# The first input projection as three fp32r passes instead of plain float32

## The chip, the cores and the metric

The kernel runs on one Trainium2 chip, on all 8 of its NeuronCores at once. Each core works on one sequence of the batch of eight, alone: there is no traffic between cores. The metric is device microseconds of the slowest core. The kernel before takes 101.49 us (median of 3 runs, 101.42 to 101.96).

Names of engines in the profile: PE is TensorE's matmuls, PEld its weight loads, DVE is VectorE, ACT is ScalarE, POOL is GpSimd, SP is SyncE, which here only issues transfers.

## The reference, cut to what matters

A sequence x has 1024 tokens of 256 features. It is normalised, and two branches are added to it.

```python
xn = layernorm(x)                                   # (1024, 256) for each sequence
# branch 1, width 384
u = xn @ Wi.T;  gate = xn @ Wg.T
y = causal_depthwise_conv(u, 4 taps) + conv_b
ig = sigmoid(y @ lru_Wi.T + bi);  rg = sigmoid(y @ lru_Wg.T + bg)
alpha = exp(-8 * softplus(lam) * rg)
xb = sqrt(1 - alpha**2 + 1e-6) * ig * y
h[t] = alpha[t] * h[t-1] + xb[t]
out1 = (gelu(gate) * h) @ Wo.T
# branch 2, width 256; prev is the token before, zero ahead of the first
xk = prev + mu_k * (xn - prev);  xr = prev + mu_r * (xn - prev)
out2 = sigmoid(xr @ W_r.T) * (relu(xk @ W_k.T)**2 @ W_v.T)
result = x + out1 + out2
```

## The kernel before, in words

**Tiling.** A core takes its 1024 tokens in two groups, A and B, of 512. Features stand on the 128 partitions, tokens along the free dimension: 256 features are two blocks of 128 (index k), 384 are three (index c). Group A is loaded, normalised and transposed in two halves of 256 tokens, so that work can start on the first half.

**Order.** Nothing schedules the program: each engine has a list of operations written out by hand, and semaphores tie the lists. An engine takes its list strictly in order, so a wait holds back all that stands behind it. The lists are at the end of each engine's block (TensorE from L463, ScalarE from L581, VectorE from L757).

**Front of group A.** VectorE computes mean and variance of a half (`statistics`, `variance`), ScalarE the square root (`deviation`), VectorE normalises into `xn`. TensorE transposes a half into PSUM (`transpose_half`), and ScalarE copies it out to `xt` in SBUF, one block k after the other (`take_xt_half`, L506). TensorE projects the half to u with Wi (`project_u_half`, L287 through the helper `mm`), in plain float32, straight from the loaded weight: 3 products of 128x256 for each k, 12 in all for both halves. A plain float32 product shows as two records in the trace.

**W_k and W_r.** VectorE takes differences of neighbouring tokens when a half of `xt` is there (`difference`, L689) and mixes them to `xk` and `xr` (`mix`, L696). TensorE multiplies these in plain float32 (`project_k`, `project_r`): 4 products of 128x512 each.

**Three passes.** The other projections (Wg, lru_Wi, lru_Wg, and Wi for group B) use fp32r. Operand and weight are each split in a rounded part (`_hi`, written by ScalarE or VectorE as fp32r) and the rest (`_lo`, a subtraction on VectorE); three products, hi with hi, lo weight with hi, hi weight with lo, are added up in PSUM. For Wi the weight is split late, on ScalarE at 29.42 us and on VectorE at 30.82 us, for group B. For `xt` of group A ScalarE rounds the whole group after u is taken (`round_xt_A`, L511), and VectorE subtracts (`split_xt`, L680).

**After the front.** VectorE makes the four taps of the convolution (`tap`, L715) from u, which ScalarE copies out of PSUM (`take_u`, L523 and L526), splits the weight of the gate (`split_weight("Wg")`, L673) and rounds y. GpSimd works out a softplus of three columns and, behind it, the reciprocal deviation of group B. TensorE runs the gate, the input gate, the transposes of group B, the recurrence gate, and then the same for group B, to the output.

**Transfers** are issued by SyncE in one row: both halves of x for group A, then Wi (into the tile z of group B, so it is called `z<-weights`), the parameters, W_k, Wg, W_r and the rest.

**Keeping TensorE at work.** Ten products of the identity (`keep_warm(WARM_UP)`) run ahead of the first transposes, and two (`KEEP_WARM`) behind them.

Of the kernel before, what the change touches and what calls it, by code (L numbers as in the profile page):

```python
# [23 lines left out]
KEEP_WARM = 2  # L24
# [34 lines left out]
def hawk_rwkv_block(nc: bass.Bass, x: bass.AP, x_t: bass.AP, weights: bass.AP, params: bass.AP, out_t: bass.AP, D, H):  # L59
# [20 lines left out]
    with ExitStack() as ctx:  # L80
# [126 lines left out]
        XT_A, XT_B = 2 * KD, 2 * KD + 1  # L207
# [77 lines left out]
        def _(pe):  # L285
# [46 lines left out]
            def project_u_half(n, k):  # L332

                t = half_tokens[n]
                pe.wait_ge(xt_taken, n * KD + k + 1)
                for c in range(KH):
                    e = mm(psA[:, c, t], full_weight("Wi", k, c * P, (c + 1) * P), xt[:, k, 1 + t.start:1 + t.stop],
                           start=(k == 0), stop=(k == KD - 1))
                    if k == KD - 1 and n == 1:
                        e.then_inc(u_ready[c], 1)  # L340

            def project_u_B():
                pe.wait_ge(w_lo_ready["Wi"], 1)
                pe.wait_ge(xt_hi_ready, 2)
                for c in range(KH):
                    pe.wait_ge(ig_taken[c], 1)
                    product(u_psum[B][:, c, :], "Wi", c, xt_hi, xt_lo, xt_lo_ready if c == 0 else None, 2
                            ).then_inc(u_ready[c], 1)

            def project_gate(g):  # L350
                if g == A:
                    pe.wait_ge(w_lo_ready["Wg"], 1)
                    pe.wait_ge(xt_hi_ready, 1)
                for c in range(KH):
                    if g == A:
                        pe.wait_ge(u_taken[c], 1)
                    else:
                        pe.wait_ge(rg_taken[c], 1)
                    last = product(gate_psum[g][:, c, :], "Wg", c, xt_hi, xt_lo, xt_lo_ready if c == 0 else None,
                                   g + 1)  # L360
                last.then_inc(gate_ready, 1)

            def project_k(g):
                if g == A:
                    pe.wait_ge(w_loaded["W_k"], 16)
                    pe.wait_ge(xt_taken, KD)
# [124 lines left out]
        def _(act):  # L491
# [17 lines left out]
            def round_xt_A():  # L509
                act.wait_ge(xt_taken, XT_A)  # L510
                nc.scalar.activation(xt_hi[:, :, :], xt[:, :, 1:1 + T], ACT.Copy).then_inc(xt_hi_ready, 1)  # L511

            def take_xt_B():
                act.wait_ge(xt_ready, XT_B)
# [69 lines left out]
            take_xt_half(0, 0)  # L584
# [347 lines left out]
```

## Time and profile before

| | us |
|---|---|
| median of 3 runs | 101.49 |
| the profiled execution | 101.4 |
| its span, slowest core (core 4) | 99.6 |
| spans of the eight cores | 98.9 to 99.6 |
| TensorE busy in the span | 94.3 (95%) |
| VectorE busy | 63.1 (63%) |
| ScalarE busy | 56.9 (57%) |
| GpSimd busy | 16.7 (17%) |

The span runs from a core's first instruction to its last. The device time of the same execution is 1.8 us longer than it. On all cores the mean granted clock is 0.830 to 0.835 of full speed. The chain of waits goes back from the last instruction to what released it, step by step; what stands in it set the end, what does not stand in it was hidden. A row of a timeline gives the start of an operation, its length, and in brackets the idle time before it with what ended that. A length includes filling and draining of the engine, so that two operations in a row can overlap by some tens of nanoseconds; the distance between starts (the pitch) is what one more of them costs. The chain is on DMA to 7.66 us, mostly on ScalarE and VectorE from 10.8 to 22.98 us, and on TensorE without a break from 23.02 to 96.3 us.

### The profile page before, as it was taken

The numbers are of one execution on the slowest core, as the hardware profiler recorded it, in microseconds if no ns is written. First come the engines' busy times: TensorE is split into PE (matmuls) and PEld (weight loads), VectorE is DVE, ScalarE is ACT, GpSimd is POOL, SyncE is SP. The second block draws the span as 40 slices with busy tenths as digits, with TensorE's granted clock in tenths as the row PEclk, the third lists the DMA queues.
The fourth block names the chain that finished last, engine by engine and source line by source line (L and its number), as shares of the span: only waits on it lengthen the run. The fifth ranks groups of instructions, "written<-read, shape, count | busy, mean of one in ns | idle before, by whom it ended". The sixth has DMA issues, their size and how long they took to land.

```text
span 99.6 us, 897 instructions; the slowest of 8 cores (98.9 to 99.6 us)
## 1 busy us (share of the span) xinstructions
PE 94.3 (95%) x298; PEld 63.3 (64%) x298; DVE 63.1 (63%) x108; ACT 56.9 (57%) x76; POOL 16.7 (17%) x29
## 2 busy tenths in 40 slices
PE   3999899999999999999999999999999999999960
PEld 3998774436888888888548888888634443444310
DVE  0476399999997377943899999700029963912230
ACT  5130679987677487668899290898499730000000
POOL 3000003899987500000000000000000000000000
PEclk9999988888888888888888888888888888888887
DMA  2978999300000033000000000000000000022023
GB/s 62 231 174 300 358 298 359 118 0 3 7 0 0 0 72 138 3 0 0 0 0 0 7 0 0 0 0 0 0 0 0 0 0 0 0 105 81 25 105 105
DMA packets 3140, 6.36 MB, mean 64 GB/s; under 512 B 448, under 2 KB 704, under 8 KB 3136
## 3 DMA queue, kind: packets, MB, share of 16 engines
q1 hardware_dynamic: 3136, 6.31, 20.0%
q8 instruction: 2, 0.03, 0.1%
q14 instruction: 2, 0.02, 0.1%
HBM read 5.26 MB, written 1.05 MB: 63 GB/s over the span
## 4 chain that ended last, share of the span: by engine, by line
PE 77%; DVE 12%; DMA 6%; SPq 1%; ACT 1%; issue 0%; DVEq 0%
PE psA L287 31%; PE psB L287 27%; PE psB L459 6%; PE psC L459 6%; DMA z<-weights 6%; DVE y L715 5%; PE psC L287 4%; DVE xk L696 1%; DVE xr L696 1%; DVE xt_lo L680 1%; PE psC L328 1%; DVE w_lo L673 1%; SPq L259 1%; DVE xr L689 1%; ACT xt L506 1%; DVE acc L745 0%
## 5 line engine op out<-in xcount | busy, mean ns | idle before, releaser
L715 DVE SCALAR_TENSOR_TENSOR y<-u,par,y 128x512 f32<-128x512 f32 x18 | 12.6, 747 | 3.6 <-ACT y L526 3.6
L579 ACT ACT_TABLE_LOAD x9 | 11.5, 1283 | 0.9 <-PEq L924 0.7
L866 POOL TENSOR_SCALAR sp<-sp 128x3 f32<-128x3 f32 x6 | 9.3, 1558 | 0.5
L827 DVE TENSOR_TENSOR a<-a,y 128x512 f32<-128x512 f32 x3 | 1.9, 692 | 9.9 <-ACT a L574 9.9
L287 PE MATMUL psA<-y_hi,w_hi 128*128 128x512 f32 x18 | 7.9, 439 | 0.0
L287 PE MATMUL psA<-y_hi,w_lo 128*128 128x512 f32 x18 | 7.8, 433 | 0.0
L287 PE MATMUL psB<-ident 128*128 128x128 f32 x24 | 5.4, 413 | 1.5 <-POOL minus_half L878 1.5
L287 PE MATMUL psA<-xt,z 128*128 128x256 f32 x24 | 6.1, 408 | 0.4 <-ACT xt L506 0.3
L459 PE MATMUL psB<-z,w_full 128*128 128x512 f32 x12 | 6.5, 699 | 0.0
L459 PE MATMUL psC<-z,w_full 128*128 128x512 f32 x12 | 6.5, 699 | 0.0
L287 PEld LDWEIGHTS psB<-ident 128*128 128x128 f32 x24 | 5.1, 323 | 1.5 <-POOL minus_half L878 1.5
L287 PE MATMUL psA<-xt_hi,w_hi 128*128 128x512 f32 x12 | 5.8, 484 | 0.1
L287 PE MATMUL psA<-y_lo,w_hi 128*128 128x512 f32 x18 | 5.7, 433 | 0.0
L287 PEld LDWEIGHTS psA<-xt,z 128*128 128x128 f32 x24 | 4.6, 200 | 1.4 <-ACT xt L506 0.5
L287 PE MATMUL psB<-y_hi,w_lo 128*128 128x512 f32 x18 | 5.4, 433 | 0.0
L287 PE MATMUL psB<-y_hi,w_hi 128*128 128x512 f32 x18 | 5.4, 433 | 0.0
L287 PE MATMUL psA<-xt_hi,w_lo 128*128 128x512 f32 x12 | 5.2, 433 | 0.0
L287 PE MATMUL psB<-y_lo,w_hi 128*128 128x512 f32 x18 | 5.1, 433 | 0.0
L564 ACT ACTIVATE alpha<-a,half_c 128x512 f32<-128x512 f32 x6 | 4.9, 816 | 0.2
L459 PEld LDWEIGHTS psB<-z,w_full 128*128 128x128 f32 x12 | 2.7, 223 | 3.6 <-issue 3.6
L459 PEld LDWEIGHTS psC<-z,w_full 128*128 128x128 f32 x12 | 2.7, 222 | 3.6 <-issue 3.6
L535 ACT ACTIVATE z<-psA 128x1536 f32<-128x1536 f32 x2 | 2.9, 1454 | 3.3 <-PE psA L287 3.3
(112 smaller groups left out, 188.5 us busy)
## 6 DMA issues: line engine op xcount, KB each, us to landing
x_in<-x SPq DMA_DIRECT2D x4, 256.0 KB, 6.6
x_in<-x_t SPq DMA_DIRECT2D x2, 512.0 KB, 7.4
z<-weights SPq DMA_DIRECT2D x2, 384.0 KB, 6.5
w_full<-weights SPq DMA_DIRECT2D x3, 256.0 KB, 7.5
out_t<-acc SPq DMA_DIRECT2D x3, 256.0 KB, 2.2
a<-weights SPq DMA_DIRECT2D x1, 576.0 KB, 8.7
hb<-weights SPq DMA_DIRECT2D x1, 576.0 KB, 10.4
w_full<-weights SPq DMA_DIRECT2D x1, 384.0 KB, 10.6
```

The source lines that it names most:

```text
L259: sp_eng.dma_start(x_in[g][:, half_tiles[n], :], x_halves[2 * g + n]).then_inc(x_loaded[g][n], 16)
L287: return nc.tensor.matmul(dst, lhs, rhs, start=start, stop=stop)
L328: last = nc.tensor.transpose(xt_psum[2][:, k, j * P:(j + 1) * P], xn[:, j, k * P:(k + 1) * P], ident[:, :])
L459: e = nc.tensor.matmul(v_psum[g][:, c, :], full_weight("Wo", k, c * P, (c + 1) * P), z[g][:, k, :], start=False, stop=(k == K - 1), skip_g ...
L506: nc.scalar.activation(xt[:, k, 1 + t.start:1 + t.stop], xt_psum[n][:, k, t], ACT.Copy).then_inc(xt_taken, 1)
L535: nc.scalar.activation(z[g][:, :, :], gate_psum[g][:, :, :], ACT.Gelu).then_inc(gate_taken, 1)
L564: nc.scalar.activation(alpha[g][:, c, :], a2[g][:, c, :], ACT.Exp, scale=half_c[:, c:c + 1], bias=half_c[:, c:c + 1]).then_inc(alpha_ready, 1)
L579: nc.scalar.activation(table_probe[:, 1 + n:2 + n], table_probe[:, 0:1], function)
L696: e = V.scalar_tensor_tensor(out=dst[:, k, :], in0=xr[:, k, :], scalar=pcol(mu, k), in1=xt[:, k, before], op0=ALU.mult, op1=ALU.add)
L715: V.scalar_tensor_tensor(out=y[:, c, :], in0=u[:, c, at:at + T], scalar=pcol("conv_w", c * TAPS + n), in1=y[:, c, :], op0=ALU.mult, op1=AL ...
L827: V.tensor_tensor(a2[B][:, c, :], a2[B][:, c, :], y[:, c, :], ALU.mult).then_inc(by_ready[c], 1)
L866: after(G.tensor_scalar(sp[:, 6, :], sp[:, 6, :], 1.0 / (2 * n + 1), None, ALU.add))
```

## The change

u of group A is no longer computed in plain float32 but in three fp32r passes, for each half of 256 tokens: rounded weight with rounded input, rest of the weight with rounded input, rounded weight with rest of the input, 6 products of 128x256 each. What is needed for it moves forward in the lists:

- ScalarE rounds Wi (`round_weight("Wi")`) behind the first deviation, ahead of the copies out of PSUM and of the second deviation. Out of PSUM it writes `xt_hi` for each k (`take_xt_high`), and then `xt` for both k at once (`take_xt`). It rounds Wg ahead of the table load and of `take_u`; `round_xt_A` and the late rounding of Wi go.
- VectorE splits Wi right behind the normalising of the second half, then splits `xt` in halves (`split_xt(0, ...)`, `split_xt(1, ...)`), each ahead of the difference of that half. The old `split_xt(A)` and the late `split_weight("Wi")` go.
- TensorE runs the transposes of the second half between the second and the third pass of the first half. `KEEP_WARM` is now 3 products of the identity where 2 were, and one more between the first two passes of the first half. W_k and W_r stand behind u as before.

```diff
@@ tensor engine
-            def project_u_half(n, k):
+            def project_u_half(n, after_first=None):
 
                 t = half_tokens[n]
-                pe.wait_ge(xt_taken, n * KD + k + 1)
-                for c in range(KH):
-                    e = mm(psA[:, c, t], full_weight("Wi", k, c * P, (c + 1) * P), xt[:, k, 1 + t.start:1 + t.stop],
-                           start=(k == 0), stop=(k == KD - 1))
-                    if k == KD - 1 and n == 1:
-                        e.then_inc(u_ready[c], 1)
+
+                def passes(tile, rhs, k, start=False, stop=False):
+                    for c in range(KH):
+                        e = mm(psA[:, c, t], weight(tile, "Wi", k, c * P, (c + 1) * P), rhs[:, k, t],
+                               start=start, stop=stop)
+                        if stop and n == 1:
+                            e.then_inc(u_ready[c], 1)
+
+                if n == 0:
+                    pe.wait_ge(w_hi_ready["Wi"], 1)
+                for k in range(KD):
+                    pe.wait_ge(xt_hi_ready, XT_STEP[n] + k + 1)
+                    passes(w_hi, xt_hi, k, start=(k == 0))
+                if n == 0:
+                    keep_warm(KEEP_WARM[1])
+                    pe.wait_ge(w_lo_ready["Wi"], 1)
+                for k in range(KD):
+                    passes(w_lo, xt_hi, k)
+                if after_first:
+                    after_first()
+                pe.wait_ge(xt_lo_ready, n + 1)
+                for k in range(KD):
+                    passes(w_hi, xt_lo, k, stop=(k == KD - 1))
...
             transpose_half(0)
-            keep_warm(KEEP_WARM)
-            pe.wait_ge(w_loaded["Wi"], 16)
-            for k in range(KD):
-                project_u_half(0, k)
-            transpose_half(1)
-            for k in range(KD):
-                project_u_half(1, k)
+            keep_warm(KEEP_WARM[0])
+            project_u_half(0, lambda: transpose_half(1))
+            project_u_half(1)
             project_k(A)
             project_r(A)
             project_gate(A)
...
@@ scalar engine
-            def take_xt_half(n, k):
+            def take_xt_high(n, k):
 
                 t = half_tokens[n]
-                act.wait_ge(xt_ready, n * KD + k + 1)
-                nc.scalar.activation(xt[:, k, 1 + t.start:1 + t.stop], xt_psum[n][:, k, t], ACT.Copy
+                act.wait_ge(xt_ready, XT_STEP[n] + k + 1)
+                nc.scalar.activation(xt_hi[:, k, t], xt_psum[n][:, k, t], ACT.Copy).then_inc(xt_hi_ready, 1)
+
+            def take_xt(n):
+                t = half_tokens[n]
+                nc.scalar.activation(xt[:, :, 1 + t.start:1 + t.stop], xt_psum[n][:, 0:KD, t], ACT.Copy
                                      ).then_inc(xt_taken, 1)
...
@@ vector engine
-            def split_xt(g):
-                dve.wait_ge(xt_hi_ready, g + 1)
-                if g == B:
-                    dve.wait_ge(xt_taken, XT_B)
-                V.tensor_tensor(xt_lo[:, :, :], xt[:, :, 1 + g * T:1 + (g + 1) * T], xt_hi[:, :, :].bitcast(F32),
+            def split_xt(chunk, t):
+                dve.wait_ge(xt_taken, chunk + 1)
+                at = 1 + (chunk == 2) * T
+                V.tensor_tensor(xt_lo[:, :, t], xt[:, :, at + t.start:at + t.stop], xt_hi[:, :, t].bitcast(F32),
                                 ALU.subtract).then_inc(xt_lo_ready, 1)
...
             normalise(1, A, second)
+            split_weight("Wi")
+            split_xt(0, half_tokens[0])
             dve.wait_ge(halo_ready, 2)
-            difference(KD, 0, HT)
+            difference(1, 0, HT)
...
             V.tensor_scalar(half_bg[:, :], pcol("bg", 0, KH), 0.5, None, ALU.mult).then_inc(bias_ready, 1)
+            split_xt(1, half_tokens[1])
             difference(XT_A, HT, HT)
             mix_k(A)
             mix_r(A)
...
-            split_xt(A)
             tap(A, 1, 2)
...
-            split_weight("Wi")
             normalise(2, B, every)
```

The three pieces below show the instructions themselves. First ScalarE, from its first deviation (`std`) to the first copy of u. `psC` holds the transposed first half, `psB` the second, and `z` is where the raw Wi and Wg lie. Before:

```order
L499 ACTIVATE std<-mean_var,eps_bias 128x2 [waits var_ready]
L506 ACTIVATE xt<-psC 128x256 [waits xt_ready]
L499 ACTIVATE std<-mean_var,eps_bias 128x2 [waits var_ready]
L506 ACTIVATE xt<-psC 128x256 [waits xt_ready]
L506 ACTIVATE xt<-psB 128x256 [waits xt_ready] x2
L579 ACT_TABLE_LOAD
```

Now:

```order
L510 ACTIVATE std<-mean_var,eps_bias 128x2 [waits var_ready]
L505 ACTIVATE w_hi<-z 128x768 [waits w_loaded_Wi]
L517 ACTIVATE xt_hi<-psC 128x256 [waits xt_ready]
L510 ACTIVATE std<-mean_var,eps_bias 128x2 [waits var_ready]
L517 ACTIVATE xt_hi<-psC 128x256 [waits xt_ready]
L521 ACTIVATE xt<-psC 128x2x256
L517 ACTIVATE xt_hi<-psB 128x256 [waits xt_ready] x2
L521 ACTIVATE xt<-psB 128x2x256
L505 ACTIVATE w_hi<-z 128x768 [waits w_loaded_Wg]
L590 ACT_TABLE_LOAD
```

The rounding of Wi stands ahead of the second deviation, each half has one copy more, and the rounding of Wg stands ahead of the table load.

VectorE, from the normalising of the second half to the mixes. `w_lo` is here the rest of Wi. Before:

```order
L667 TENSOR_SCALAR xn<-x_in,mean_var,rstd 128x256 x2
L689 TENSOR_TENSOR xr<-xt 128x2x256
L769 SCALAR_TENSOR_TENSOR sp<-par 128x3
L770 TENSOR_SCALAR half_bi<-par 128x3
L771 TENSOR_SCALAR half_bg<-par 128x3
L689 TENSOR_TENSOR xr<-xt 128x2x256
L696 SCALAR_TENSOR_TENSOR xk<-xr,par,xt 128x512 x2
```

Now:

```order
L679 TENSOR_SCALAR xn<-x_in,mean_var,rstd 128x256 x2
L685 TENSOR_TENSOR w_lo<-z,w_hi 128x768
L691 TENSOR_TENSOR xt_lo<-xt,xt_hi 128x2x256
L700 TENSOR_TENSOR xr<-xt 128x2x256
L782 SCALAR_TENSOR_TENSOR sp<-par 128x3
L783 TENSOR_SCALAR half_bi<-par 128x3
L784 TENSOR_SCALAR half_bg<-par 128x3
L691 TENSOR_TENSOR xt_lo<-xt,xt_hi 128x2x256
L700 TENSOR_TENSOR xr<-xt 128x2x256
L707 SCALAR_TENSOR_TENSOR xk<-xr,par,xt 128x512 x2
```

Three subtractions came in ahead of `xk`, one of them between the second half of `xt` and its difference.

TensorE, from the first transposes (`psC<-ident,xn`) to W_k. Before:

```order
L319 MATMUL psC<-ident,xn 128x128 x4
L287 MATMUL psB<-ident 128x128 x2
L287 MATMUL psA<-xt,z 128x256 x6
L319 MATMUL psB<-ident,xn 128x128 x4
L287 MATMUL psA<-xt,z 128x256 x6
L287 MATMUL psC<-xk,w_full 128x512 x4
```

Now:

```order
L320 MATMUL psC<-ident,xn 128x128 x4
L288 MATMUL psB<-ident 128x128 x3
L288 MATMUL psA<-xt_hi,w_hi 128x256 x6
L288 MATMUL psB<-ident 128x128
L288 MATMUL psA<-xt_hi,w_lo 128x256 x6
L320 MATMUL psB<-ident,xn 128x128 x4
L288 MATMUL psA<-xt_lo,w_hi 128x256 x6
L288 MATMUL psA<-xt_hi,w_hi 128x256 x6
L288 MATMUL psA<-xt_hi,w_lo 128x256 x6
L288 MATMUL psA<-xt_lo,w_hi 128x256 x6
L288 MATMUL psC<-xk,w_full 128x512 x4
```

12 plain products became 36 fp32r products, and the second transposes now stand behind 12 of these and an identity product.

## Rows read from the trace of the kernel before

**Rows 1.** The chain of waits of the slowest core: start us, length us, what ended last.
```profile
1.63 6.03 DMA z<-weights
7.71 2.86 PE psA L287 x12
...
10.82 0.67 ACT xt L506 x2
...
11.51 0.70 DVE xr L689
...
12.24 1.42 DVE xk L696 x2
13.65 1.32 DVE xr L696 x2
...
20.30 1.14 DVE xt_lo L680
...
22.10 0.88 DVE w_lo L673
...
23.02 5.02 PE psA L287 x18
28.04 7.09 PE psB L287 x27
...
96.35 0.42 DVE acc L745
```

**Rows 2.** TensorE's timeline: start us, length us (its modelled end included), operation, [idle before].
```profile
1.52 4.64 PE L287 MATMUL psB<-ident 128*128 128x128 f32 x20 [1.52 <-POOL minus_half L878]
...
10.40 0.60 PE L319 MATMUL psB<-ident,xn 128*128 128x128 f32 x4
11.26 3.28 PE L287 MATMUL psA<-xt,z 128*128 128x256 f32 x12 [0.26 <-ACT xt L506]
14.36 4.38 PE L287 MATMUL psC<-xk,w_full 128*128 128x512 f32 x8
18.56 4.38 PE L287 MATMUL psB<-xr,w_full 128*128 128x512 f32 x8
```

**Rows 3.** ScalarE's timeline, the same columns.
```profile
6.91 0.29 ACT L499 ACTIVATE std<-mean_var,eps_bias 128x2 f32<-128x2 f32 x1
7.09 0.37 ACT L506 ACTIVATE xt<-psC 128x256 f32<-128x256 f32 x1
...
12.90 0.19 ACT L591 ACTIVATE sp<-sp 128x3 f32<-128x3 f32 x1
13.59 0.60 ACT L523 ACTIVATE u<-psA 128x512 f32<-128x512 f32 x1 [0.50 <-PE psA L287]
14.08 0.77 ACT L526 ACTIVATE y<-psA,par 128x512 f32<-128x512 f32 x1
...
17.97 0.87 ACT L494 ACTIVATE w_hi<-z 128x768 fp32r<-128x768 f32 x1
```

**Rows 4.** VectorE's timeline, the same columns.
```profile
7.22 0.17 DVE L664 RECIPROCAL rstd<-std 128x2 f32<-128x2 f32 x1 [0.62 <-ACT std L499]
7.42 0.74 DVE L667 TENSOR_SCALAR xn<-x_in,mean_var,rstd 128x256 f32<-128x256 f32 x2
...
30.82 0.95 DVE L673 TENSOR_TENSOR w_lo<-z,w_hi 128x768 fp32r<-128x768 f32 x1
33.90 1.39 DVE L667 TENSOR_SCALAR xn<-x_in,mean_var,rstd 128x256 f32<-128x256 f32 x4 [2.12 <-POOL rstd L885]
```

**Rows 5.** Stretches of the slowest core: busy us (instructions) by engine, granted TensorE clock, DMA.
```profile
11.00:12.00 1.00, 0.74 (x3) 0.68 (x4) 0.49 (x1) 0.98 (x3) 0.00 (x0) 1.00 0.95 346
12.00:13.00 1.00, 1.00 (x5) 0.87 (x4) 0.96 (x3) 0.99 (x3) 0.00 (x0) 0.82 0.99 295
```

**Rows 6.** TensorE's timeline on core 1.
```profile
6.44 0.66 PE L319 MATMUL psC<-ident,xn 128*128 128x128 f32 x4 [1.01 <-DVE xn L667]
```

**Rows 7.** Groups of weight loads: line, engine, tile, shapes, count | busy us, mean ns | idle before.
```profile
L287 PEld LDWEIGHTS psA<-xt_hi,w_lo 128*128 128x128 f32 x12 | 2.6, 219 | 0.7 <-issue 0.3
```

More of the change, by code:

```diff
@@ L23 @@
 WARM_UP = 10
-KEEP_WARM = 2
+KEEP_WARM = (3, 1)
 LOG1P_TERMS = 7
@@ L206, in hawk_rwkv_block @@
         xn_ready = sem("xn_ready")
-        XT_A, XT_B = 2 * KD, 2 * KD + 1
+        XT_A, XT_B = 2, 3
+        XT_STEP = (0, KD, 2 * KD)
         xt_ready = sem("xt_ready")
@@ L330, in transpose_B @@
                 last.then_inc(xt_ready, 1)
-            def project_u_half(n, k):
+            def project_u_half(n, after_first=None):
                 t = half_tokens[n]
-                pe.wait_ge(xt_taken, n * KD + k + 1)
-                for c in range(KH):
-                    e = mm(psA[:, c, t], full_weight("Wi", k, c * P, (c + 1) * P), xt[:, k, 1 + t.start:1 + t.stop],
-                           start=(k == 0), stop=(k == KD - 1))
-                    if k == KD - 1 and n == 1:
-                        e.then_inc(u_ready[c], 1)
+                def passes(tile, rhs, k, start=False, stop=False):
[19 more added lines that the diff above has]
+                    passes(w_hi, xt_lo, k, stop=(k == KD - 1))
             def project_u_B():
-                pe.wait_ge(w_lo_ready["Wi"], 1)
-                pe.wait_ge(xt_hi_ready, 2)
+                pe.wait_ge(xt_hi_ready, XT_STEP[2] + 1)
                 for c in range(KH):
                     pe.wait_ge(ig_taken[c], 1)
-                    product(u_psum[B][:, c, :], "Wi", c, xt_hi, xt_lo, xt_lo_ready if c == 0 else None, 2
+                    product(u_psum[B][:, c, :], "Wi", c, xt_hi, xt_lo, xt_lo_ready if c == 0 else None, 3
                             ).then_inc(u_ready[c], 1)
@@ L358, in project_gate @@
                         pe.wait_ge(rg_taken[c], 1)
-                    last = product(gate_psum[g][:, c, :], "Wg", c, xt_hi, xt_lo, xt_lo_ready if c == 0 else None,
-                                   g + 1)
+                    last = product(gate_psum[g][:, c, :], "Wg", c, xt_hi, xt_lo)
                 last.then_inc(gate_ready, 1)
@@ L365, in project_k @@
                     pe.wait_ge(w_loaded["W_k"], 16)
-                    pe.wait_ge(xt_taken, KD)
+                    pe.wait_ge(xt_taken, 1)
                 else:
@@ L583, in _ @@
             deviation(0)
-            take_xt_half(0, 0)
+            round_weight("Wi")
+            take_xt_high(0, 0)
             deviation(1)
-            take_xt_half(0, 1)
+            take_xt_high(0, 1)
+            take_xt(0)
             for k in range(KD):
-                take_xt_half(1, k)
+                take_xt_high(1, k)
+            take_xt(1)
+            round_weight("Wg")
             preload_table(ACT.Exp, 1)
@@ L795, in _ @@
             V.tensor_scalar(std[:, :], mean_var[:, :, 1], EPS, None, ALU.add).then_inc(std_ready, 1)
[L796 removed]
             normalise(2, B, every)
             input_gated_A()
[L799 removed]
+            split_xt(2, slice(0, T))
             difference(XT_B, T, T)
```

10 lines of the change are left out of this document (1 added, 9 removed).

## The prediction, made before the changed kernel had run

> **What bounds the kernel now.** I read the chain of waits first, then the timelines of three engines up to 36 us, then the granted clock. In the chain [rows 1] the reader is to see three stretches. Up to 7.66 us it is the transfer of Wi (1.63 + 6.03). From there TensorE makes the first half of u, then ScalarE copies the second transposed half out, and from 11.51 to 22.98 us everything hangs on VectorE. From 23.02 us to the last step at 96.35 TensorE is never released by anybody else: the rest is one solid TensorE run of 73.3 us. So a change at the front is worth exactly what it does to the moment at which the gate's products start, 23.02 us now, provided that nothing behind runs dry.
>
> Who holds the gate? Two arms arrive almost together. VectorE's rest of Wg is ready at 22.98 us [rows 1]. TensorE runs u's second half from 11.26, W_k from 14.36, W_r from 18.56 [rows 2]; the pitch of W_k is 18.56 - 14.36 = 4.20 us, so W_r is through at 22.76. TensorE is thus only 0.2 us ahead of VectorE, and both arms must get shorter for a gain. Its own arm begins with the copies out of PSUM, 10.82 + 0.67 = 11.49 us [rows 1]; `xk` is ready at 12.24 + 1.42 = 13.66 us, 0.7 us before TensorE asks for it at 14.36.
>
> **What the change takes away.** An fp32r product of 512 columns costs 7.09/27 = 0.263 us [rows 1], so one of 256 columns should cost 0.131 at the granted clock of 0.81. A plain product of 256 columns costs (14.36 - 11.26)/6 = 0.52 us [rows 2]; three passes 0.39. For 12 products that is 6.2 us against 4.7: TensorE does 1.5 us less work. At full clock (granted 1.00 up to 12 us, [rows 5]) a pass is 0.131 x 0.81 = 0.107 us. That gain counts only if the passes don't have to wait. They do.
>
> **What it adds on the path, step by step** (slowest core).
> 1. ScalarE now waits for Wi, 7.66 us, and rounds it. The same operation took 0.87 us [rows 3], so 7.70 to 8.57. Behind it in ScalarE's list are the first copy and the second deviation. Lengths overlap by up to 0.1 us (the row at 6.91 has 0.29, and the next starts at 7.09), so the copy starts at 8.50. Two copies take 0.67, one 0.37, hence 0.3 for the first; the deviation runs 8.8 to 9.08 us. It ran at 6.91 before.
> 2. VectorE, which waits for that deviation, needs 0.20 to the normalising and 0.74 for it [rows 4]: ready at 10.04, where it was 8.16. The rest of Wi takes 0.95 [rows 4], 9.97 to 10.92.
> 3. TensorE has done its first pass (inputs at 8.9 and 9.34, six products) by 9.7 us and the identity product behind it. The second pass starts at 10.95 and takes 6 x 0.107 = 0.64: the transposes start at 11.6, where they started at 10.40 [rows 2].
> 4. The first copy of the second half comes 0.42 us after their start (10.40 to 10.82): 12.02. Two copies 0.67, then the new copy of both blocks as `xt`, 0.60 like the other one of 512 columns [rows 3], less the overlap: 13.2 us, against 11.49. That is 1.7 us late.
> 5. VectorE: the split of the second half, 0.61 by pitch (a subtraction of the size of `xr`'s 0.70, [rows 1]), the difference 0.70, the mix 1.42: `xk` is ready at 13.2 + 0.02 + 0.61 + 0.72 + 1.42 = 15.97 us, against 13.66.
> 6. TensorE's u: after the transposes the third pass of the first half, then 18 products from 12.7 us at 0.131, the end at 15.06; with full clock 14.6. The third pass of the second half needs its split at 13.9 and starts at 14.3, no wait. So u itself ends 0.3 to 0.7 us later than now although it is less work, and then TensorE stands idle to 16.0 us for `xk`. That wait is new. Behind it in TensorE's list stand W_k, W_r and the gate, and everything else waits for TensorE.
> 7. W_k and W_r take 8.40 us: 24.4 us. VectorE's arm: from the end of the mixes (13.65 + 1.32 = 14.97) to the rest of Wg (22.98) lay 8.01 us, of which the split of `xt`, 1.14, is gone [rows 1]. Mixes end at 15.97 + 1.32 = 17.29; plus 6.87 gives 24.16. The gate starts at 24.4 instead of 23.02.
>
> **Sum: +1.4 us.** The profiled execution took 101.4 us, 0.1 below the median of the runs shown, so the forecast is 102.8 us.
>
> **What I cost at nothing, and its cover.** The third and fourth identity products: ten cost 4.64 us [rows 2], 0.46 each at the low clock level; one lies in TensorE's wait before 8.9 us, one in that before 10.95; without the cover 0.2 to 0.46 each. Rounding Wg before `take_u`: ScalarE goes from 13.2 through 0.8 of rounding and the 1.6 us that lay between 11.49 and 13.09 (table load and exponential, [rows 3]) to u at 15.6; the first u is out of PSUM after 0.60 + 0.77 less overlap, at 16.8, and VectorE wants it at 17.29. Cover 0.5 us; beyond it VectorE's arm pays in full, but has 0.25 us to spare itself. GpSimd's softplus begins some 2.2 us later; its last product feeds the normalising of group B, which starts at 33.90 after 2.12 us of waiting for GpSimd [rows 4]. The transposes of group B follow the 45 products of the gate and the input gate: 24.4 + 18 x 0.263 + 7.09 = 36.2 us. GpSimd may be 1.9 us late before this costs; part of its delay is taken back, since its operations stretch only while VectorE works without pause, which now ends about 1.2 us later and not 2.2. The late rounding and splitting of Wi lay in idle time of their engines: removing them gains nothing.
>
> **Bounds.** No row shows an fp32r product of 256 columns. From below it is 0.107. From above it is the weight load: a load lasts 0.219 us [rows 7], and if loads could not overlap, a pass would cost that. But four transposes with four loads took 0.60 us in all [rows 2], 0.15 each with the drain, so I take the column count. No row shows a copy of 2 blocks of 256 columns: between 0.60 and twice 0.37 = 0.74. The split in halves lies between 0.61 and 0.70. Together that is 102.5 to 103.2 around the forecast.
>
> **The rivals.**
> *The low clock level, slower still.* TensorE now idles three times: up to 8.9 us, 9.9 to 10.95, 15.06 to 16.0. The identity products at the start ran at 0.23 us a record [rows 2], the level of 1.2 GHz. If it falls back there, the second pass costs 0.64 more and the transposes 0.2: 103.6; if it stays there up to 16 us, u ends at 18.0 and the forecast becomes 104.8. Against it: core 1 idled 1.01 us and ran its transposes right after in 0.66 [rows 6], the fast pace. 13%.
>
> *Weight loads set the pace, slower still.* At 0.219 a pass the transposes come at 12.3 and the 24 products after them end at 18.1 us in place of 16.0: 104.9. 5%.
>
> *VectorE is not late.* If the subtractions or the copy were cheaper than their rows, `xk` could only gain the 0.9 us of idle: W_k at 15.06, 102.1, or 101.7 with full clock to the end of u. 9%.
>
> *The reduced clock comes later: faster.* The granted clock fell from 1.00 to 0.82 at 12 us [rows 5], 4.6 us after TensorE began its fast dense run. Now the front is thinner. If the same 4.6 us count from the dense run at 16.0, it falls at 20.6: W_k and W_r gain 4.6 x 0.23 = 1.06, but VectorE still holds the gate until 24.16, and 0.25 of it is left: 102.55. From 24.16 on each microsecond at full clock gives 0.23. Break-even needs (24.16 - 23.02)/0.23 = 5.0 us more, a fall after 29.1 us; at 33 us the time would be 100.5. For it: the front has pauses. Against it: TensorE is still active for over half of 9 to 15 us on all cores at once, and the fall came early before. 8%, of which 5 beyond break-even by over 0.5 us.
> The Trainium skill, TensorE: Matmul & The Clock Gate, Part 1, says that a peak-current limiter takes a die to 13/16 of the clock some microseconds after a third core on it starts dense matmuls. The 0.82 of [rows 5] agrees with 13/16; by that rule a thinner front defers the fall, and the sum would be between 102.8 and the 100.5 above.
>
> **How the numbers follow.** Forecast with its bounds 65%, low level 13, weight loads 5, VectorE not late 9, later fall 8. What a measurement of this kernel can tell from no change is about 0.5%, that is 101.0 to 102.0 us. Slower: 65 + 13 + 5, 4 of the 9 and 1 of the 8, 88 in 100 less 2 for small errors of several terms: 0.86. Same: 0.09. Faster: 0.05. The range goes from 101.9, the case where VectorE is not late, to 103.9, the milder case of the low level; the likeliest case's own range is 102.5 to 103.2.
>
> **What would show it.** In the changed profile: the second deviation starting behind `w_hi<-z` near 8.8 us; second transposes near 11.6; `xk` ready near 16.0 with TensorE idle before W_k and VectorE as its releaser; the gate starting near 24.4 with no wait of over 0.3 us for Wg's rest; no new wait behind; 36 passes with pitches of 0.107 to 0.131. I am wrong if W_k starts before 15 us, if the clock is 1.00 beyond 20 us, or if a pass costs about 0.2.

## The result, and the profile after

The changed kernel takes 92.19 us (median of 4 runs, 91.59 to 92.5), the kernel before 101.45 us in the same measurement. The ratio is 0.906, with a 95% interval of 0.900 to 0.913. The forecast was 102.8 us, with a range of 101.9 to 103.9. It was wrong in sign and by 10.6 us.

The granted clock of TensorE tells why. Of the kernel before all cores stood at 0.830 to 0.835 of full speed. Of the changed kernel (span and mean granted clock of a core):

```profile
core 0: 89.6 us, clock 0.996
core 4: 89.6 us, clock 1.000
core 6: 90.3 us, clock 0.978
core 7: 90.7 us, clock 0.976
```

The stretches of core 4, the slowest core before, show that the fall of [rows 5] is not there at all (columns as there):

```profile
0.00:12.00 12.00, 8.30 (x50) 7.92 (x51) 6.19 (x22) 4.11 (x9) 0.84 (x10) 1.00 0.78 222
12.00:24.00 12.00, 9.78 (x40) 5.43 (x38) 10.91 (x21) 10.84 (x18) 4.89 (x8) 1.00 0.52 174
24.00:60.00 36.00, 35.98 (x154) 28.23 (x155) 31.01 (x49) 27.95 (x35) 6.85 (x12) 1.00 0.05 15
60.00:90.00 30.00, 26.36 (x74) 13.55 (x72) 15.07 (x20) 13.59 (x18) 0.00 (x0) 1.00 0.09 35
```

Here is the chain of waits of that core (start, length, what ended last):

```profile
7.33 0.84 ACT w_hi L505
...
9.51 0.96 DVE w_lo L685
...
10.51 0.97 PE psA L288 x6
...
12.40 0.50 ACT xt L521
...
12.92 0.69 DVE xt_lo L691
13.62 0.61 DVE xr L700
...
14.25 1.42 DVE xk L707 x2
...
23.09 0.88 DVE w_lo L685
...
24.02 4.47 PE psA L288 x18
28.49 6.14 PE psB L288 x27
...
65.76 3.43 PE psB L288 x8
...
86.40 0.42 DVE acc L756
```

And its TensorE timeline:

```profile
8.58 0.99 PE L288 MATMUL psA<-xt_hi,w_hi 128*128 128x256 f32 x6 [1.46 <-ACT xt_hi L517]
...
11.32 0.60 PE L320 MATMUL psB<-ident,xn 128*128 128x128 f32 x4
...
12.47 0.84 PE L288 MATMUL psA<-xt_hi,w_hi 128*128 128x256 f32 x6
13.15 0.84 PE L288 MATMUL psA<-xt_hi,w_lo 128*128 128x256 f32 x6
...
15.81 3.67 PE L288 MATMUL psC<-xk,w_full 128*128 128x512 f32 x8 [1.14 <-DVE xk L707]
...
24.02 0.50 PE L288 MATMUL psA<-xt_hi,w_hi 128*128 128x512 f32 x1 [1.10 <-DVE w_lo L685]
```

The reader is to see two things. First, the front really became slower: the gate starts at 24.02 us instead of 23.02 [rows 1], and in front of it TensorE idles 1.14 us for `xk` and 1.10 for the rest of Wg. Second, from there to the last step lie 86.40 - 24.02 = 62.4 us instead of 96.35 - 23.02 = 73.3. No TensorE instruction went from that part; they got shorter. 27 fp32r products took 7.09 us and take 6.14, eight records of plain products took 4.20 us by pitch [rows 2] and take 3.43. So on core 4: +1.0 us of front, -10.95 us behind, -10.0 in span (99.6 to 89.6).

| core 4, us | before | forecast | after |
|---|---|---|---|
| Wi there | 7.66 | 7.66 | 7.30 |
| second transposes start | 10.40 | 11.6 | 11.32 |
| `xt` out of PSUM | 11.49 | 13.2 | 12.90 |
| `xk` ready | 13.66 | 15.97 | 15.66 |
| gate starts | 23.02 | 24.4 | 24.02 |
| gate to last step | 73.3 | 73.3 | 62.4 |

### The profile page after: what moved, and what is told of

It reads as the page before. It is cut to its first block, busy times and chain, and to the rows that moved or that the text cites. A ratio compares the mean times of both kernels' runs of the same rounds, so it can differ in the third digit from the quotient of the medians.

```text
span 90.7 us, 930 instructions; the slowest of 8 cores (89.1 to 90.7 us)
## 1 busy us (share of the span) xinstructions
PE 81.6 (90%) x314; PEld 56.2 (62%) x314; DVE 63.2 (70%) x109; ACT 56.7 (63%) x77; POOL 12.6 (14%) x29
## 4 chain that ended last, share of the span: by engine, by line
PE 71%; DVE 14%; DMA 7%; ACT 2%; SPq 1%; issue 1%; DVEq 0%
PE psA L288 28%; PE psB L288 26%; DMA z<-weights 7%; DVE y L726 6%; PE psB L474 6%; PE psC L474 6%; PE psC L288 4%; DVE w_lo L685 2%; DVE xk L707 2%; DVE xr L707 1%; PE psC L329 1%; PE psB L320 1%; ACT w_hi L505 1%; SPq L260 1%; DVE xt_lo L691 1%; ACT xt_hi L517 1%
## 5 line engine op out<-in xcount | busy, mean ns | idle before, releaser
L590 ACT ACT_TABLE_LOAD x9 | 11.5, 1283 | 0.9 <-PEq L936 0.7
L288 PE MATMUL psA<-xt_hi,w_hi 128*128 128x256 f32 (+1 forms) x24 | 7.3, 375 | 2.7 <-ACT xt_hi L517 1.6
L288 PE MATMUL psA<-xt_hi,w_lo 128*128 128x256 f32 (+1 forms) x24 | 7.0, 365 | 0.7 <-DVE w_lo L685 0.7
L288 PEld LDWEIGHTS psA<-xt_hi,w_hi 128*128 128x128 f32 x24 | 4.1, 204 | 4.4 <-DVE w_lo L685 1.9
L288 PE MATMUL psA<-xt_lo,w_hi 128*128 128x256 f32 (+1 forms) x24 | 6.3, 378 | 0.0
L474 PE MATMUL psC<-z,w_full 128*128 128x512 f32 x12 | 5.3, 592 | 0.0
L474 PE MATMUL psB<-z,w_full 128*128 128x512 f32 x12 | 5.3, 592 | 0.0
L288 PEld LDWEIGHTS psA<-xt_hi,w_lo 128*128 128x128 f32 x24 | 4.1, 207 | 1.6 <-DVE w_lo L685 0.9
L663 DVE BATCH_NORM_STATS2 stats<-x_in 128x6 f32<-128x256 f32 x8 | 2.9, 413 | 2.7 <-DMA x_in<-x 2.7
L288 PEld LDWEIGHTS psA<-xt_lo,w_hi 128*128 128x128 f32 x24 | 4.4, 224 | 0.5
L878 POOL TENSOR_SCALAR sp<-sp 128x3 f32<-128x3 f32 x6 | 4.4, 732 | 0.5
```

The costliest lines, as they stand in the source:

```text
L288: return nc.tensor.matmul(dst, lhs, rhs, start=start, stop=stop)
L474: e = nc.tensor.matmul(v_psum[g][:, c, :], full_weight("Wo", k, c * P, (c + 1) * P), z[g][:, k, :], start=False, stop=(k == K - 1), skip_g ...
L590: nc.scalar.activation(table_probe[:, 1 + n:2 + n], table_probe[:, 0:1], function)
L663: e = V.bn_stats(stats[:, j, :], x_in[g][:, j, :])
L878: after(G.tensor_scalar(sp[:, 6, :], sp[:, 6, :], 1.0 / (2 * n + 1), None, ALU.add))
```

## The experiments

What had to be explained was not the front but the clock. The recorded clocks of all cores in all runs gave a first fact: a core falls to 0.81 together with one neighbour. Cores 0 and 1, 2 and 3, 4 and 5, 6 and 7 go in pairs. A pair counts here as fallen when the mean clock of both cores is below 0.9. Of the kernel before, 56 of 68 pairs fell in the 17 executions with recorded clocks (h0 included), at least one in each, so the slowest core was a fallen one in every run. Cores of pairs that did not fall ended at 89.0 to 91.4 us, median 89.9, and in the changed kernel (0 of 16 pairs fell) at 88.4 to 90.7, median 89.6. So at the same clock the two kernels are equal within half a microsecond. The time of a kernel here is decided by whether any of four pairs falls. Where that was chance, I give the single times.

The share of the kernel before was not the same at all times: 4 of 4 pairs in its profile, 7 of 12 beside e1 to e4, 5 of 8 beside f1 to f4, 14 of 16 beside g1, g2, g5 and h0 (on another chip), 26 of 28 beside i2 to i4. A count is best held against the one taken beside it. Pairs of one execution may also not be independent of each other, so small counts say little. Two pairs with 0.92 to 0.93 on both cores, one of the kernel before (91.4 and 91.2 us) and one of i3 (93.7 and 93.8 us), are not counted as fallen; no trace shows them.

| kernel | pairs fallen | times, us |
|---|---|---|
| before | 56 of 68 | 101.2 to 102.0 |
| changed | 0 of 16 | 91.6 to 92.5 |
| e1, front filled, light products | 0 of 8 | 92.1, 92.2 |
| e2, changed order, plain u | 0 of 8 | 92.7, 94.5 |
| e3, before, pause of 2.3 us and more | 0 of 12 | 97.6 to 98.0 |
| e4, before, no identity products | 0 of 8 | 94.3, 95.1 |
| f1, before, pause under 1 us | 9 of 16 | 101.0 to 101.7 |
| f2, before, 5 identity products | 1 of 12 | 94.2, 94.6, 102.2 |
| f3, before, identity as weight of u | 1 of 8 | 91.7, 100.8 |
| f4, front filled, heavy products | 5 of 8 | 102.8, 103.3 |
| g1, before, 5 us later | 8 of 8 | 106.7, 106.7 |
| g2, before, transfers held | 8 of 8 | 102.3, 102.4 |
| g5, faster order | 2 of 12 | 91.4, 100.5, 100.5 |
| i2, before, pause of 1.5 to 2 us | 2 of 20 | 95.3 to 103.1 |
| i3, before, the same filled | 1 of 12 | 93.4, 93.7, 103.0 |
| i4, faster order, W_k waits | 0 of 16 | 89.8 to 91.3 |

**e1: are the pauses the cause?**

```diff
-KEEP_WARM = (3, 1)
+KEEP_WARM = (10, 1)
...
                     keep_warm(KEEP_WARM[1])
+                    for i in range(8):
+                        mm(psB[:, 2, 0:HT], weight(w_hi, "Wi", i % KD, 0, P), xt_hi[:, i % KD, t], start=True,
+                           stop=True)
```

> The changed kernel with TensorE's two early waits (about 7.3 to 8.9 us and 9.9 to 10.9 us) filled: 10 identity products instead of 3, and 8 fp32r products of real data into an unused bank. Theory A (the granted clock falls to 0.81 when TensorE starts its fast run at the front without pauses, whatever it computes): the clock falls at about 12 us and stays at 0.81, time about 102.8 us. Theory B (the plain float32 products of u bring the fall): clock stays at 1.00, time about 92 us. Theory C (it takes full transfers and full matmuls together): as A.

Measured: 92.1 and 92.2 us. A stretch of core 3:

```profile
7.00:12.00 5.00, 4.68 (x40) 4.52 (x39) 2.95 (x7) 2.06 (x5) 0.00 (x0) 1.00 0.99 322
```

TensorE was busy for 4.68 of 5 us between 7 and 12, and the clock stayed. A busy engine alone does not bring the fall. What Theory B gave for this run came, but e2 is the run that tests it.

**e2: is it the plain products?**

```diff
-                for k in range(KD):
-                    pe.wait_ge(xt_hi_ready, XT_STEP[n] + k + 1)
-                    passes(w_hi, xt_hi, k, start=(k == 0))
+                pe.wait_ge(xt_taken, n + 1)
+                plain(0)
...
                 pe.wait_ge(xt_lo_ready, n + 1)
-                for k in range(KD):
-                    passes(w_hi, xt_lo, k, stop=(k == KD - 1))
+                plain(1)
```

> The changed kernel's order and waits on all engines, but u of group A in 12 plain float32 products again, put where the passes stand. Theory A (pauses at the front keep the clock): clock 1.00, time 92 to 94 us. Theory B (kind of product): the clock falls to 0.81, time about 103 us. Theory C: between, the pauses cover half of the transfers; clock 1.00 is likelier.

Measured: 92.7 and 94.5 us, no pair at 0.81. Core 3:

```profile
7.00:12.00 5.00, 3.14 (x21) 2.76 (x20) 3.43 (x11) 2.60 (x7) 0.00 (x0) 1.00 0.99 304
12.00:24.00 12.00, 10.89 (x34) 5.89 (x33) 11.18 (x20) 10.84 (x17) 5.08 (x9) 1.00 0.51 169
```

So plain products for u, W_k and W_r in one run from 11.5 to 22.5 us are no cause by themselves. Theory B fell. The passes as such are not what the change gained by: with the changed kernel's order and waits, plain products of u, which start at 9.0 to 9.7 us here, keep the clock too.

**e3 and e4: a pause ahead of u, and no warm-up**, both in the kernel before.

```diff
             pe.wait_ge(w_loaded["Wi"], 16)
+            pe.wait_ge(w_loaded["Wg"], 16)
```

> The kernel before, with one edit: u's first product also waits for the transfer of Wg, which puts one pause of about 2.4 us (7.7 to 10.1 us) ahead of u; after it TensorE runs on without a pause. Theory A in the form that one pause at the start of the fast run is enough: clock 1.00, time about 101.4 + 2.4 - 0.19 x 84 = 88 to 91 us. Theory A in the form that the length of the unbroken run counts: the fall comes about 2.4 us later, at 14.5 us, time about 103.5 us. Theory B: the fall comes, 103.5 us. Theory C: transfers run to 17 us, so the fall comes, 103.5 us.

```diff
-            keep_warm(WARM_UP)
             transpose_half(0)
-            keep_warm(KEEP_WARM)
```

> The kernel before without any identity products: TensorE starts with the first transposes at 6 us, at the low clock level. Theory A: the fast run begins later (about 10 us) but is unbroken, so the fall to 0.81 comes by about 15 us and the time is 101.4 plus 1.5 to 3 us for the slow start. If it is the jump in load soon after the start that counts, and the slower start softens it, the clock stays at 1.00 and the time is about 92 us. Theory B: as the first, 103 to 104 us.

Neither fell to 0.81. Both went to the low level of 1.2 GHz (granted 0.50) for spells: in e3 on 7 of 8 cores at the start of u, behind a wait of 2.3 to 4.1 us, and in both between 24 and 33 us on 7 of 8 cores, behind a wait of 2.04 us for the rest of Wg. These spells are part of why they are slower than the changed kernel; in e3 u also starts late. Neither of e3's forms came true, 88 to 91 us or a fall and 103.5: it took 97.6 to 98.0. For e4 Theory A gave a fall, and the softer start gave about 92 us; 94.3 and 95.1 came. In e4 the first half of u ran slowly, in 3.9 to 5.2 us by core, on core 4 in 4.63 us for the records that took 2.86 in the kernel before:

```profile
7.41 4.63 PE L287 MATMUL psA<-xt,z 128*128 128x256 f32 x12
```

So the same real plain products, begun at the same place, did not bring the fall when they ran at the slow pace (0 of 8 pairs, against 7 of 12 beside it).

**f1 and f2: how small a change at the front is enough?**

```diff
-KEEP_WARM = 2
+KEEP_WARM = 0
```

> The kernel before without the two identity products behind the first transposes: a pause of up to 0.9 us ahead of u, all else the same. Theory D (the fall to 0.81 needs both: TensorE at work without a pause since the start, and plain float32 products of real data in that stretch): if a pause of this length counts, clock 1.00 and 90 to 92 us; if only pauses of over 1 us do, the fall at 12 us and 101.4 us stay. Theory E (any small change at the front averts it): 90 to 92 us.

```diff
-WARM_UP = 10
+WARM_UP = 5
```

> The kernel before with 5 identity products at the start instead of 10: TensorE pauses about 3.8 to 5.95 us, before the first transposes, and u starts at 7.7 us unpaused as before. Theory D: the pause breaks the stretch, clock 1.00, 90 to 94 us (some of it at the low level of 1.2 GHz). Rival F (only the load in the microseconds just ahead of 12 us counts, from u's start on): the fall stays, unless TensorE is still at the low level there; 101.4 us.

f1 fell in 9 of 16 pairs, the kernel before beside it in 5 of 8: that a pause of under 1 us lowers the share is not shown, and the time stays, as one fallen pair is enough. In f2 one pair of 12 fell, with a mean clock of 0.86 to 0.87. That would fit a later fall than in the kernel before, but the run has no trace. On f2's traced core 4 the first half of u took 4.35 us where it took 2.86, so f2 is, like e4, a run with a slower start of the real products.

**f3 and f4: what is in the array.**

```diff
-                    e = mm(psA[:, c, t], full_weight("Wi", k, c * P, (c + 1) * P), xt[:, k, 1 + t.start:1 + t.stop],
+                    e = mm(psA[:, c, t], ident[:, :], xt[:, k, 1 + t.start:1 + t.stop],
```

> The kernel before with the identity as weight in u of group A (u is then not the reference's): the same plain float32 products in form, number and place, but with an array that holds almost only zeros. If the fall is driven by the current that real weights draw: no fall at 12 us; it comes later, 14 to 20 us, from W_k and W_r, time 99 to 101 us, or not at all, 90 to 91 us. If only the engine's being busy counts: fall at 12 us, 101.4 us.

```diff
             keep_warm(KEEP_WARM[0])
+            pe.wait_ge(w_loaded["Wi"], 16)
+            for i in range(3):
+                mm(psB[:, 2, 0:HT], full_weight("Wi", 0, 0, P), xn[:, i % 2, :], start=True, stop=True)
...
                     keep_warm(KEEP_WARM[1])
+                    for i in range(2):
+                        mm(psB[:, 2, 0:HT], full_weight("Wi", 0, 0, P), xn[:, i % 2, :], start=True, stop=True)
```

> The changed kernel with its two early waits on TensorE filled by plain float32 products of real data (3 from 7.7 us, 2 behind the first pass). Theory D: fall to 0.81 at about 12 us, time about 102.8 us. Rival G (the fp32r passes or the pauses at 14.4 and 23 us avert it): clock 1.00, 92 us.

f3 has the same products as the kernel before, in the same places, with a weight of almost only zeros, so u is not the reference's. One pair of 8 fell, where 5 of 8 fell beside it; such counts only point that way. f4 is the changed kernel with plain products of real data in the place of e1's filling, and it brings the fall back:

```profile
core 0: 90.1 us, clock 1.000
core 1: 89.6 us, clock 1.000
core 2: 101.5 us, clock 0.831
core 3: 101.1 us, clock 0.835
core 4: 101.2 us, clock 0.835
core 5: 101.4 us, clock 0.835
core 6: 89.4 us, clock 0.993
core 7: 90.7 us, clock 1.000
```

Core 2 of it by stretches:

```profile
7.00:12.00 5.00, 4.90 (x33) 4.28 (x32) 3.08 (x9) 2.06 (x5) 0.00 (x0) 1.00 0.98 306
12.00:13.00 1.00, 1.00 (x10) 1.00 (x10) 0.71 (x4) 0.50 (x2) 0.00 (x0) 0.85 0.93 292
13.00:20.00 7.00, 6.35 (x29) 4.36 (x29) 6.17 (x13) 6.42 (x12) 0.63 (x2) 0.81 0.79 275
```

The fall is at 12 us, where it was before. The other cores of the same execution ended at 89.4 to 90.7 us. So plain products of real data between 7.9 and about 11 us are enough to bring the fall back. e1 and f4 differ in two things, though, the kind of the products and their start. The first real products of core 4, in e1 and in f4:

```profile
9.13 0.94 PE L288 MATMUL psA<-xt_hi,w_hi 128*128 128x256 f32 x6
```

```profile
7.89 1.46 PE L288 MATMUL psB<-xn,z 128*128 128x256 f32 x6
```

No run has real fp32r products at 7.9 us. What the change took away may be the plain form of the products or, as e2, i2 and i3 suggest, only their early start in one unbroken run: 7.1 to 7.7 us in the kernel before, 8.1 to 9.0 us in the changed one, whose first pass waits for the rounding of Wi and is followed by another wait.

The Trainium skill, TensorE: Matmul & The Clock Gate, Part 1, describes a peak-current limiter at 13/16 of the clock which all-zero operands do not trip. f3, with 1 pair of 8 against 5 of 8, leans the same way, though its operands are not all zeros. The Trainium skill also says there that the whole die is taken down; here it was pairs of cores, 2 to 5 in the fence above, and the measurement decides.

**g1 and g2: time since the start, and the transfers**, both in the kernel before. In g1 the first transfer also waits for GpSimd's clearing.

```diff
+            for n in range(5):
+                G.memset(scratch[:, :], 0.0).then_inc(delay, 1)
+                pool.wait_ge(delay, n + 1)
             G.memset(ident[:, :], 0.0).then_inc(setup_pool, 1)
```

> The kernel before with everything put off by several microseconds: GpSimd clears a scratch tile five times before it makes the identity, and the first transfer waits for that. The shape of the load is as before, its place after the program's start is later. If the fall belongs to the shape of the load (TensorE at full clock with real plain products within a few microseconds of its own start), it comes as late as all else: time 101.4 us plus the delay, clock about 0.84. If it belongs to the time since the program's start, clock 1.00 and about 91 us plus the delay.

```profile
17.00:19.00 2.00, 2.00 (x11) 1.73 (x10) 1.97 (x4) 1.73 (x5) 0.00 (x0) 1.00 0.98 339
19.00:20.00 1.00, 1.00 (x4) 0.52 (x4) 1.00 (x3) 1.00 (x3) 0.00 (x0) 0.97 1.08 300
20.00:24.00 4.00, 4.00 (x9) 1.66 (x8) 3.90 (x11) 4.00 (x7) 2.18 (x4) 0.81 0.78 261
```

The fall moved to 17 to 20 us with the work, in all pairs: it belongs to the shape of the load.

```diff
-            for name in ("W_k", "Wg", "W_r", "lru_Wi", "lru_Wg"):
+            load_weight("W_k")
+            sp_eng.wait_ge(xt_taken, XT_A)
+            for name in ("Wg", "W_r", "lru_Wi", "lru_Wg"):
```

> The kernel before with all transfers from Wg on held back until the second half of xt is out of PSUM (11.5 us), so that TensorE's products of 9 to 18 us meet an idle or late memory. If the fall needs the transfers beside the products: clock 1.00, 91 to 93 us (W_r and lru_Wi come up to 1 us late). If it doesn't: fall at 12 us in most pairs, 101.4 to 103 us.

```profile
9.00:12.00 3.00, 2.74 (x15) 2.20 (x14) 0.69 (x1) 1.37 (x3) 0.00 (x0) 1.00 0.00 0
18.00:19.00 1.00, 1.00 (x4) 0.48 (x3) 1.00 (x3) 1.00 (x2) 0.83 (x3) 0.98 1.02 322
19.00:20.00 1.00, 1.00 (x4) 0.40 (x3) 1.00 (x2) 0.97 (x2) 0.91 (x2) 0.81 0.89 270
```

With no transfer on this core between 9 and 12 us all pairs still fell, but later: at 15 to 20 us, where the unedited kernel on the same chip (h0) fell at 12 to 15. So transfers beside the first real products are not needed. That transfers play no part is not shown: they had started again at about 12 us, and were at 1.02 of the DMA engines' time when the clock of this core fell. In the six traces with fallen cores (before, f1, f4, g1, g2, h0) the DMA share in the microsecond of the fall was 0.75 or more on each of the 44 cores. Whether a fall needs them, or only comes sooner with them, is open.

**h0: the kernel before, unedited, for a core that keeps its clock.**

> The kernel before, unedited, for a trace in which some cores may keep the clock: in the runs so far the cores fell to 0.81 in pairs (0 and 1, 2 and 3, ...), 16 of 24 pairs. If the fall alone makes the difference of 9 us, a core of a pair that keeps 1.00 ends at 89 to 90 us, starts the gate at 22.98 us or a little later after a wait of about 2 us for VectorE, and may drop to the low level for some microseconds after this wait. If the changed kernel's order gained something by itself, such a core ends later than 91 us.

All four pairs fell, 101.6 us, so no core here shows the old order at full clock. What the run shows is that the moment varies: 12 to 15 us by pair, and within 0.3 us the same for the two cores of a pair.

**g5: a faster order.**

```diff
             deviation(0)
-            round_weight("Wi")
-            take_xt_high(0, 0)
             deviation(1)
+            round_weight("Wi")
+            take_xt_high(0, 0)
...
+                if after_first:
+                    after_first()
                 if n == 0:
                     keep_warm(KEEP_WARM[1])
                     pe.wait_ge(w_lo_ready["Wi"], 1)
                 for k in range(KD):
                     passes(w_lo, xt_hi, k)
-                if after_first:
-                    after_first()
```

> The changed kernel with ScalarE's second deviation ahead of the rounding of Wi, and TensorE's second transposes between the first and the second pass. By the rows the transposed second half is out of PSUM at about 10.9 us instead of 13.9, xk is ready at 13.8, and the gate starts at about 22.0 us where the changed kernel's traced core has 25.2 and core 4 about 24: 2 us less, 89.5 to 90.5 us, if the clock holds 1.00. If an early start of the dense load is what brings the fall, this order brings it back: 100 to 101 us.

Cores that kept the clock ended at 87.2 to 89.6 us, median 87.7: the order is worth 1.9 us, as its rows promised. Two of 12 pairs fell, against 14 of 16 beside it, and two of three runs took 100.5 us.

**i2 and i3: idle time, or a later start of real products?** i2 has one wait more; i3 has the same wait with `KEEP_WARM = 10`.

```diff
             pe.wait_ge(w_loaded["Wi"], 16)
+            pe.wait_ge(bias_ready, 2)
```

> The kernel before with one wait more: u's first product waits for VectorE's last small operation (9.1 us), a pause of 1.5 to 2 us after the identity products; all products, their kind and the unbroken run behind them are as before. Theory P (a pause between the clock's rise and the dense run of real products averts the fall): clock 1.00, 90 to 92.5 us, some cores with a spell at the low level. Theory Q (the pause does not count, only how dense the real load is in the microseconds after): falls in most pairs, 101.5 to 102.5 us.

> The same wait with 10 identity products in place of 2, so that TensorE stays busy up to u at about 9.2 us, but with next to nothing in the array. Theory P in the strict sense (it takes idle time): falls, 101.5 to 102.5 us. If it is enough that the real load starts 1.5 us later, or starts from a busy engine: clock 1.00, 90 to 91.5 us.

2 of 20 and 1 of 12 pairs fell, against 26 of 28 beside them. In both u starts some 1.5 us later, at about 9.1 us, and whether TensorE idles or multiplies the identity until then makes no difference that these counts can show. Idle time is not needed. Neither range of i2's expectation was met: its three runs without a fallen pair took 95.3 to 96.8 us, and in the traced one 4 of 8 cores had the low level of 0.50 after the pause. i3 was expected at 90 to 91.5 us with the clock kept, and took 93.4 and 93.7. It is also the nearest trace at full clock of the order before. Its core 0, chain of waits:

```profile
24.45 5.97 POOL sp L867
...
35.24 0.42 DVE xn L668
...
35.80 1.32 PE psC L328 x8
```

and GpSimd of the changed kernel's core 0:

```profile
25.80 1.22 POOL L878 TENSOR_SCALAR sp<-sp 128x3 f32<-128x3 f32 x1
...
32.02 1.05 POOL L897 TENSOR_TENSOR rstd<-std,minus_half 128x4 f32<-128x4 f32 x1 [1.33 <-DVE std L808]
```

At full clock the old order has a wait of its own: one of GpSimd's operations lasts 5.97 us beside VectorE's unbroken work, the deviation of group B comes late, and TensorE waits for the normalising at 35.2 us. From the gate's start (24.36 us on that core) to its span's end (91.2) lie 66.8 us. In the changed kernel the longest such operation lasts 1.22 us, GpSimd waits 1.33 us for VectorE instead, and core 0 needs 65.6 us (24.04 to 89.6).

**i4: the faster order with a pause that costs little.** TensorE is 1.1 us early at the gate in g5, so a pause before W_k is nearly free.

```diff
                     pe.wait_ge(xt_taken, 1)
+                    pe.wait_ge(xr_ready, 1)
```

> The faster order (second deviation ahead of the rounding of Wi, second transposes ahead of the second pass) with one wait more: W_k's first product also waits for xr, which puts a pause of about 1.4 us between u and W_k at 13.7 us. Theory P/Q alike expect fewer falls since the dense run of 11 us is cut in two: clock 1.00 in all pairs and 89.5 to 90.5 us (the gate at 22.1 instead of 21.85 us). If the pauses between passes are what counts, and not one between u and W_k, falls stay in one pair of six and the time is 91 or 100.5 us by chance.

Measured: 90.13 us (89.81 to 91.27, 4 runs), ratio to the kernel before 0.888, interval 0.884 to 0.891: faster than the kernel before. All four times also lie below those of the changed kernel (91.6 to 92.5), which were taken in another measurement. No pair of 16 fell. The chain of core 0:

```profile
13.75 1.34 DVE xr L708 x2
...
15.34 3.67 PE psC L288 x8
...
22.44 4.19 PE psA L288 x18
...
84.55 0.42 DVE acc L757
```

Nothing but TensorE stands in it from 15.34 us on, so VectorE no longer holds the gate. The chain enters the gate at 22.44 us, 1.6 sooner than on core 0 of the changed kernel. That the added wait is what took the 2 in 12 of g5 to 0 in 16 fits the other runs, but counts this small don't prove it, and g5 ran on another chip.

## Why the prediction was wrong

**The front up to `xk`:** right. With Wi 0.36 us sooner on this core than before, each time of steps 1 to 5 came out within 0.1 us of the forecast, and the wait for `xk` is there.

**The two arms to the gate:** half right. VectorE's arm was forecast at 24.16 us and is 23.97. But TensorE's own arm was to be the later one, at 24.4, with no wait of over 0.3 us for the rest of Wg. Measured is a wait of 1.10 us, because W_k and W_r took 7.1 us at full clock and not 8.40. That the gate's start, 24.02, is near the forecast is luck to that extent: the two arms were forecast 0.2 us apart, and the one that did not get shorter set it.

**The price of a pass:** 0.107 us was assumed at full clock, (13.15 - 12.47)/6 = 0.113 was measured. The upper bound of 0.219 for weight loads didn't come true.

**Step 7 and the sum:** this is where it failed. W_k and W_r (8.40 us) and everything behind the gate (73.3 us) were carried over at the granted clock of 0.81, as in [rows 5]. The step has its words in the prediction's first paragraph, that a change at the front is worth exactly what it does to the moment at which the gate's products start. The 73.3 us never stood in the sum as a term. They were 62.4 us, and W_k with W_r 7.1. The reduced clock was treated as a property of the chip under this kernel; it is an event near 12 us that the load at the front can set off or avert (f4, i3), and the change edited exactly that load. A clock of 1.00 beyond 20 us, one of the prediction's own signs of being wrong, is what came.

**The rival "the reduced clock comes later"** had the mechanism and a chance of 8%. It had two mistakes. It looked for the fall at some later moment, up to 33 us at most, and never asked for the case without a fall; by the rule that it takes from the Trainium skill, too, a thinner front only defers the fall, where 0 of 16 pairs fell. And "the front has pauses" was the wrong reason, since e1 filled the pauses and i3 left next to none. What counts is which products run there and when the real ones start (e1 against f4, i3). Its price per microsecond was also off: 0.23 us saved for each microsecond at full clock is the pure clock ratio. It fits a plain product (4.20/3.43 = 1.22) and not an fp32r product (7.09/6.14 = 1.15). Its 4.6 us has no row either: from u's start at 7.71 to the fall at 12 us lie 4.3 us.

**Slips in the sums**, none of which decides anything: with `xk` 0.9 us sooner the case "VectorE is not late" gives 101.9 us and not 102.1, and about 101.4 with full clock to the end of u and not 101.7. The 0.52 us of a plain product of 256 columns was read mostly behind the fall; ahead of it six took 2.69 us (7.71 to 10.40), 0.45 each, so the old u was less work than the 6.2 us given.

**The rival of the low clock level** came true on two cores. Core 7 is the slowest of the profiled execution with 90.7 us; its granted clock was 0.50 to 0.60 between 11 and 14 us, and its gate started at 25.16 us, 1.14 later than on core 4. Of that 0.37 is a later arrival of Wi (7.67 us); the other 0.8 is the level, where 0.84 was forecast.

```profile
12.00:13.00 1.00, 1.00 (x7) 1.00 (x6) 0.34 (x4) 0.27 (x1) 0.00 (x0) 0.50 1.03 320
```

**GpSimd** was costed at nothing with the remark that it would be late by less than 1.9 us. It is in fact earlier than before: its last product for the decay ended at 30.7 us on core 0, and at 32.7 on core 4 before. That was luck; i3 shows that at full clock the old order would have paid for it.

**What stays open:** why a pair falls. Shown is that it comes with the shape of the load and not with the time since the start (g1), that it doesn't need transfers in the first microseconds of real products (g2), that real plain products from 7.9 us on bring it to the changed kernel (f4), and that starting real products 1.5 us later behind the same warm-up makes it rare (i2, i3). That it is tied to what the array holds is likely from f3 and from e1 against f4, but f3's counts are small, and e1 and f4 differ in the start too. Whether running transfers are needed is open: none of the 44 traced falls came without them, and behind the gate, where 62 us just as dense don't bring one, they are nearly idle (0.05 of the DMA engines' time from 24 to 60 us on core 4 of the changed kernel). Not explained either way is why the heavy run of e2 from 11.5 us on, with its transfers running up to 18 us, doesn't bring it.

## What to carry to other kernels

A granted clock below full speed in the rows is a cost to be explained, not a unit to count in: ask when it fell, what ran just ahead of it, and whether the change touches that. Compare cores inside one execution first; a fallen pair beside three that kept the clock says what the fall costs without any second kernel. When the front is edited, real heavy products that start 1.5 us later can be worth more than a front that is a microsecond shorter, and an order that is better by its rows should be run several times before it is believed.

## What was not expected of the hardware

- The clock fell in pairs of cores, at 11.5 to 20 us, and no traced fallen pair came back before its end: 0.831 to 0.835 in mean against 0.99 to 1.00 for the others of the same execution (f4), 11 us of 90.
- At full clock an fp32r product of 512 columns costs 6.14/27 = 0.227 us and one at 0.81 costs 0.263; the ratio is 0.87 and not 0.81. Plain products follow the clock (3.43/4.20 = 0.82).
- A wait of 2.04 us ahead of the gate was followed by the low level of 1.2 GHz on 7 of 8 traced cores in e3 and in e4, on 3 of 8 in f2, and on none in i3. The waits of 1.1 us at the same place in the changed kernel were followed by it on none.
